# FFN1 of two blocks inside the attention of the last two, its gate by tanh and its products on GpSimd

### What is the reference?

```python
x = x + ln(attention(ln(x)) @ Wo)            # 16 query heads, 4 key heads, causal, head size 16
gate, up = ln(x) @ W1.T, ln(x) @ W3.T        # FFN1: 256 -> 1024
x = x + ln(fwht(silu(gate) * up) @ W2.T)     # fwht: Walsh-Hadamard over 1024
x = x + ln(ln(x) mixed by (Wr + Wc) + bias)  # a 256 x 256 matrix of decays
w = golden_weights(ln(x), Wr)                # 8 experts, weights by a router
x = x + ln(sum_e w[e] * (silu(h @ Wg[e]) * (h @ Wu[e])) @ Wd[e])
```

### What does the change do?

Of the four blocks' FFN1, blocks 0 and 1 (`NE = 2`) are computed by items `fg`, `fu`, `fh`, `fd` placed in steps 8 to 15 of the attention, one unit for each 128 hidden columns, through the bank `misc`. Silu is written out: GpSimd forms `(g*u/2) * tanh(g/2) + g*u/2`; ScalarE gives tanh, a copy of the gate, half of up, and the high part; VectorE no longer multiplies there. The down sums of a block come in two halves, the first copied out, the second added. Preparation of weights is moved to earlier steps (weights of FFN1 from steps 5 to 9 to steps 1 to 4; W2 from 10 to 13 to 5 and 6). The second stage keeps 16 units of FFN1 (`NU0 = (NB - NE) * C0`), and its list is dealt anew.

```diff
+NE = 2
+NU0 = (NB - NE) * C0
+def early_ffn():
+    places = {}
+    def unit(b, c, s, i):
+        places.setdefault(s, []).extend([(i, ("fg", b, c)), (i + 1, ("fu", b, c)), (i + 7, ("fh", b, c))])
+    def down(b, half, s, i):
+        places.setdefault(s, []).extend([(i + 2 * c, ("fd", b, half, c)) for c in range(KC)])
+    for c, (s, i) in enumerate(((8, 15), (9, 5), (9, 14), (10, 4), (10, 13), (11, 5), (11, 13), (12, 17))):
+        unit(0, c, s, i)
+    down(0, 0, 10, 15)
+    down(0, 1, 12, 26)
+    for c, (s, i) in enumerate(((13, 4), (13, 11), (13, 18), (14, 3), (14, 9), (14, 18), (15, 4), (15, 11))):
+        unit(1, c, s, i)
+    down(1, 0, 14, 11)
+    down(1, 1, 15, 20)
...
-        if s == 3:
-            at(1, ("decay",))
-        if s in (5, 6, 7, 9):
-            at(2, ("prep13", (5, 6, 7, 9).index(s)))
-        if s in (10, 12):
-            at(2, ("hadamard", (s - 10) // 2))
-        if s in (11, 13):
-            at(5, ("w2T", (s - 11) // 2, 0))
+        if s == 0:
+            at(7, ("decay",))
+        if s in (1, 2, 3, 4):
+            at(1, ("prep13", s - 1))
+        if s in (5, 6):
+            at(3, ("hadamard", s - 5))
+            at(12, ("w2T", s - 5, 0))
...
     # GpSimd
+            if kind == "fu":
+                pool.wait_ge(S["misc_drained"], misc_no[it] + 1)
+                link(g.tensor_tensor(early_u[:], early_g, early_u[:], ALU.mult))
+                link(g.tensor_tensor(early_t, early_t, early_u[:], ALU.mult))
+                g.tensor_tensor(early_u[:], early_u[:], early_t, ALU.add).then_inc(S["early_h"], 1)
+            elif kind == "fh":
+                pool.wait_ge(S["early_hi"], n + 1)
+                hi, lo = early_hid[c % len(early_hid)]
+                g.tensor_tensor(lo[:], early_u[:], hi[:].bitcast(F32), ALU.subtract).then_inc(S["early_lo"], 1)
...
     # ScalarE
+                elif kind == "fg":
+                    n = early_no[("fu",) + it[1:]]
+                    if n:
+                        act.wait_ge(S["early_h"], n)
+                    cp(early_g, misc)
+                    nc.scalar.activation(early_t, misc, ACT.Tanh, scale=0.5).then_inc(S["misc_drained"], 1)
+                elif kind == "fu":
+                    n = early_no[it]
+                    if n:
+                        act.wait_ge(S["early_lo"], n)
+                    nc.scalar.activation(early_u[:], misc, ACT.Copy, scale=0.5).then_inc(S["misc_drained"], 1)
+                elif kind == "fh":
+                    act.wait_ge(S["early_h"], C0 * b + c + 1)
+                    cp(early_hid[c % len(early_hid)][0][:], early_u[:]).then_inc(S["early_hi"], 1)
+                elif kind == "fd" and it[2] == 0:
+                    cp(early_y[it[1]][:, it[3], :], misc).then_inc(S["misc_drained"], 1)
...
     # TensorE
+                elif kind in ("fg", "fu"):
+                    for c in range(KC):
+                        whi, wlo = (w[:, c, P * u:P * (u + 1)] for w in w13[kind == "fu"])
+                        mm(misc, whi, XE[:, c, :], start=(c == 0), stop=False)
+                        m = mm(misc, wlo, XE[:, c, :], start=False, stop=(c == KC - 1))
+                    m.then_inc(S["misc_full"], 1)
+                elif kind == "fd":
+                    for j, (hi, lo) in enumerate(early_hid):
+                        whi, wlo = (w[:, first + j, P * c:P * (c + 1)] for w in w2)
+                        mm(misc, whi, hi[:], start=(j == 0), stop=False)
+                        mm(misc, whi, lo[:], start=False, stop=False)
+                        m = mm(misc, wlo, hi[:], start=False, stop=(j == len(early_hid) - 1))
+                    m.then_inc(S["misc_full"], 1)
...
     # second stage: a unit waits until its block's routing has been issued
+        b, u = divmod(n - NU0, UB)
+        while 0 <= b < NB and (u == 0 and ("x3T", b) not in plan or u == 1 and ("rows", b, 0) not in plan):
+            run_slot()
```

More of the change, by code:

```diff
@@ L46 @@
 C0 = H0 // P
+EARLY_GAP = 328
 E = 8
@@ L71 @@
 LEAD = 4
-NU0 = NB * C0
+NE = 2
+NU0 = (NB - NE) * C0
 UB = E * FC
@@ L95, in exp_tiles @@
             for h in range(R // hs) for kt in range(TB * qb + TB) for pr in range(h, h + hs // 2)]
+def early_ffn():
[12 more added lines that the diff above has]
+    down(1, 1, 15, 20)
+    return places
 def attention_plan():
@@ L125, in attention_plan @@
     later = []
+    early = early_ffn()
     issue_maxima(2)
@@ L148, in attention_plan @@
             at(8, ("ln_stats", ("post", qb - 1)))
-            at(10, ("ln_apply", ("post", qb - 1)), ("x1", qb - 1))
+            at(11, ("ln_apply", ("post", qb - 1)), ("x1", qb - 1))
         if qb + 1 < NB:
@@ L164, in attention_plan @@
             at(4, ln(3)[1])
-        if s == 3:
-            at(1, ("decay",))
-        if s in (5, 6, 7, 9):
-            at(2, ("prep13", (5, 6, 7, 9).index(s)))
-        if s in (10, 12):
-            at(2, ("hadamard", (s - 10) // 2))
-        if s in (11, 13):
-            at(5, ("w2T", (s - 11) // 2, 0))
-            at(9, ("w2T", (s - 11) // 2, 1))
+        if s == 0:
[5 more added lines that the diff above has]
+            at(12, ("w2T", s - 5, 0))
+            at(15, ("w2T", s - 5, 1))
+        if s == 6:
+            at(1, ("ln_stats", ("ffn", 0)))
+            at(5, ("ln_apply", ("ffn", 0)))
+        if s == 7:
+            at(4, ("x1T", 0))
+        if s == 9:
+            at(8, ("ln_stats", ("ffn", 1)))
+            at(12, ("ln_apply", ("ffn", 1)))
+        if s == 12:
+            at(22, ("x1T", 1))
+        if s == 13:
+            at(20, ("ln_stats", ("ffn", 2)))
+            at(24, ("ln_apply", ("ffn", 2)))
         if s == 14:
-            at(6, ("ln_stats", ("ffn", 0)))
-            at(8, ("ln_apply", ("ffn", 0)))
-            at(11, ("x1T", 0))
+            at(27, ("x1T", 2))
+        for i, it in early.get(s, ()):
+            at(i, it)
         for i in range(n):
@@ L212, in ffn_plan @@
     STATS = 2
-    APPLY = 3
+    APPLY = 2
     SPLIT = 2
-    WEIGHTS = 3
+    WEIGHTS = 2
     VECTOR_COST = {"lsf": 18, "lsm": 18, "lsd": 30, "lse": 18, "lsz": 18, "lfm": 13, "lfe": 13, "add": 11,
@@ L219, in ffn_plan @@
     VECTOR_SLOT = 22
-    NEXT_ROUTE = 5
-    FIRST_ROUTE = 19
-    SPLITS = {C0 + 4 * e: ("split_gu", e) for e in range(E - 2)}
+    NEXT_ROUTE = (NU0 + 1, NU0 + UB, NU0 + 2 * UB - 1)
+    SPLITS = {5 + 2 * e: ("split_gu", e) for e in range(E - 2)}
     SPLITS.update({NU0: ("split_dn", 0), NU0 + 3: ("split_dn", 1), NU0 + 5: ("split_gu", E - 2),
@@ L229, in ffn_plan @@
     holder = None
+    urgent = None
     def after_ffn(b):
-        return [([("evac", b)], 1), ([("yT", b)], 1), ([("ls", ("f", b))], STATS),
-                ([("lf", ("f", b))], 1), ([("add", ("f", b))], 1)]
+        return ([([("evac", b)], 1)] if b >= NE else []) + [
+            ([("yT", b)], 1), ([("ls", ("f", b))], STATS), ([("lf", ("f", b))], 1), ([("add", ("f", b))], 1)]
     def mixing(b):
@@ L255, in run_slot @@
     def run_slot():
-        nonlocal slot, holder
+        nonlocal slot, holder, urgent
         load = 0
@@ L261, in run_slot @@
             if slot < ch[0] or kind in TAKE and holder not in (None, ch):
+                continue
+            if kind == "yT" and ch[1][0][0][0][1] > 1 and urgent in chains:
                 continue
@@ L268, in run_slot @@
             plan.extend(items)
+            if kind == "gate":
+                urgent = [slot + 1, after_ffn(0) + mixing(0) + before_experts(0)]
+                chains.insert(0, urgent)
+                chains.append([slot + 12, after_ffn(1)])
             what = items[0][1][0] if kind == "lf" else ""
@@ L277, in run_slot @@
         slot += 1
-    chains.append([1, [([it], 1) for it in LAST_BLOCK] + [([("gate",)], 1)] + rows(1)])
+    chains.append([1, [([it], 1) for it in LAST_BLOCK] + [([("gate",)], 1)] + rows(NB - 1)])
     for n in range(NU + 2):
[L281 to L285, removed]
+        b, u = divmod(n - NU0, UB)
+        while 0 <= b < NB and (u == 0 and ("x3T", b) not in plan or u == 1 and ("rows", b, 0) not in plan):
+            run_slot()
+        if n in NEXT_ROUTE:
+            b = NEXT_ROUTE.index(n) + 1
+            chains.insert(0, [slot, mixing(b) + before_experts(b)])
         if NU0 + UB < n < NU and (n - NU0) % UB == 1:
@@ L296, in ffn_plan @@
             if k < NU0 and k % C0 == C0 - 1:
[L297 to L301, removed]
+                b = NE + k // C0
+                parts = after_ffn(b)
+                chains.append([0, parts[0:1]])
+                chains.append([slot + (0 if b < NB - 1 else 12), parts[1:]])
             elif k >= NU0 and (k - NU0) % UB == UB - 1:
@@ L323, in sandwich_kernel @@
     exp_no = index_of(plan1, ("exp",))
-    misc_no = index_of(plan1 + LAST_BLOCK, ("xT", "qkv", "kT", "qT", "qmT", "oT", "aT", "y", "w2T", "x1T"))
+    misc_no = index_of(plan1 + LAST_BLOCK, ("xT", "qkv", "kT", "qT", "qmT", "oT", "aT", "y", "w2T", "x1T",
+                                             "fg", "fu", "fd"))
```

(93 more changed lines are left out.)

### Where does the old version spend its time?

How to read it: one execution, slowest core, us unless ns; L and a number is a source line. 1 busy time by engine, 2 the same in 40 slices (tenths; PEclk the granted TensorE clock), 3 DMA queues, 4 the chain that set the end, 5 groups by cost and what they waited for, 6 DMA issues and landing times.

```text
span 924.5 us, 13795 instructions
## 1 busy us (share of the span) xinstructions
PE 754.1 (82%) x5252; PEld 473.9 (51%) x5252; DVE 625.2 (68%) x1150; ACT 516.7 (56%) x727; POOL 399.2 (43%) x445
## 2 busy tenths in 40 slices
PE   1577777677877677877788998899989999999994
PEld 0333333232322222222236876688778778778883
DVE  7788797989979989898606556667764574452211
ACT  1356587657877667777893644445534433443322
POOL 4103577108810313000003665467567666756763
PEclk9889799989979989899999998999999999999998
DMA  3001100100010000100000010031111011011000
GB/s 102 23 2 24 46 1 10 61 1 1 24 24 25 1 1 1 46 1 1 1 1 1 24 46 23 0 138 46 46 47 46 23 46 46 23 47 46 23 0 23
DMA packets 20785, 25.30 MB, mean 27 GB/s; under 512 B 3280, under 2 KB 19152, under 8 KB 19696
## 3 DMA queue, kind: packets, MB, share of 16 engines
q1 hardware_dynamic: 20720, 24.43, 8.4%
HBM read 20.17 MB, written 2.16 MB: 24 GB/s over the span
## 4 chain that ended last, share of the span: by engine, by line
PE 45%; DVE 33%; ACT 12%; issue 6%; POOL 3%; DMA 0%; ACTq 0%; POOLq 0%; DVEq 0%
DVE pmax L751 20%; ACT pexp L830 7%; PE pair L1453 5%; PE pair L1455 5%; PE pair L1454 5%; PE pair L1416 3%; PE pair L1418 3%; PE pair L1417 3%; PE pair L956 3%; PE pair L938 3%; PE pair L1447 2%; PE pair L1448 2%; PE tail L976 2%; PE tail L1486 1%; DVE dtmp L701 1%
## 5 line engine op out<-in xcount | busy, mean ns | idle before, releaser
L751 DVE TENSOR_REDUCE pmax<-pair 128x2 f32<-128x1024 f32 (+3 forms) x320 | 325.8, 1060 | 49.8 <-PE pair L938 31.6
L830 ACT ACTIVATE pexp<-pair 128x1024 bf16<-128x1024 f32 (+3 forms) x320 | 278.4, 897 | 94.3 <-PE pair L962 56.7
L1290 DVE TENSOR_TENSOR act<-act,pair 128x512 f32<-128x512 f32 x96 | 65.8, 686 | 186.4 <-ACT act L1203 186.2
L1134 POOL TENSOR_TENSOR hid<-act,hid 128x512 fp32r<-128x512 f32 x96 | 125.4, 1307 | 133.1 <-ACT hid L1175 133.1
L956 PE MATMUL pair<-qmt,kz 64*128 64x512 bf16 (+3 forms) x640 | 122.8, 381 | 48.9 <-DVE pmax L751 43.0
L938 PE MATMUL pair<-kz,qt 64*128 64x512 bf16 (+3 forms) x640 | 122.8, 381 | 46.8 <-ACT pexp L830 24.7
L1175 ACT ACTIVATE hid<-act 128x512 fp32r<-128x512 f32 x96 | 60.5, 630 | 142.9 <-POOL act L1163 120.5
L1163 POOL TENSOR_TENSOR act<-act,wb 128x512 f32<-128x512 f32 x64 | 88.4, 1381 | 46.7 <-DVE act L1290 46.7
L649 POOL TENSOR_TENSOR sdb<-veb,half 128x4 bf16<-128x4 bf16 x12 | 12.3, 1024 | 222.4 <-DVE veb L693 222.4
L1203 ACT ACTIVATE act<-pair 128x512 f32<-128x512 f32 x96 | 57.0, 593 | 69.6 <-PE pair L1455 39.8
L956 PEld LDWEIGHTS pair<-qmt,kz 64*128 64x128 bf16 x640 | 31.5, 95 | 124.9 <-DVE pmax L751 81.5
(11 more groups left out here) (203 smaller groups left out, 1408.0 us busy)
## 6 DMA issues: line engine op xcount, KB each, us to landing
wb<-router_rows SPq DMA_DIRECT2D x8, 1024.0 KB, 4.7
stage<-in_wg SPq DMA_DIRECT2D x8, 256.0 KB, 2.7
stage<-in_wu SPq DMA_DIRECT2D x8, 256.0 KB, 2.9
stage<-in_wd SPq DMA_DIRECT2D x8, 256.0 KB, 5.0
out_x<-x SPq DMA_DIRECT2D x4, 512.0 KB, 2.9
kz<-kstack SPq DMA_DIRECT2D x12, 128.0 KB, 2.4
x<-in_x SPq DMA_DIRECT2D x4, 256.0 KB, 3.4
stage<-in_w1t SPq DMA_DIRECT2D x2, 512.0 KB, 3.9
```

The lines of the kernel that those rows point to most:

```text
L751: nc.vector.tensor_reduce(pmax[s % 2][:, R * t + pr:R * t + pr + 3:2, c], pair[score_no[it] % 3][:, :, 0:w], AX.X, ALU.max).then_inc(S["ma ...
L830: nc.scalar.activation(pexp[n % PEXP][:, :, c0:B], pair[score_no[it] % 3][:, :, c0:B], ACT.Exp, scale=DH ** -0.5).then_inc(S["exp_done"], 1)
L1134: g.tensor_tensor(hid[n % 3][1][:], act_s[n % 3][:], hid[n % 3][0][:].bitcast(F32), ALU.subtract).then_inc(S["lo_done"], 1)
```

### How fast was the old version?

| | |
|---|---|
| median of 3 runs | 928.24 us (927.57 to 930.02) |
| profiled execution: own time, span | 926.36 us, 924.5 us |
| TensorE busy | 754.1 us (82%) |
| VectorE busy | 625.2 us (68%) |
| ScalarE busy | 516.7 us (56%) |
| GpSimd busy | 399.2 us (43%) |
| mean granted TensorE clock | 0.947 |

### What was expected?

It took the attention to be paced by exponentials and maxima sharing three PSUM pairs, and the part behind it by TensorE's matmuls. From 928 us, plus 24 exposed, minus 41 gained, it forecast 911 us, range 893 to 927.

### What happened to the run time?

Slower: a run takes 11.8% more time than it did.

The kernel takes 1037.99 us (1035.6 to 1043.25) against 929.07 us in the same comparison: a ratio of 1.118, 95% interval 1.113 to 1.123. It is 109 us slower. The profiled execution took 1035.60 us, its span is 1033.8 us.

The account below looks back on a forecast made before the run.

Parts of the forecast that it names:

- About half of the inserted 51 us is exposed, 24 us: Attention of the last two blocks: of 51 us of TensorE work inserted there, about 24 us would lengthen the kernel.
- ScalarE's passes, about 38 us: Attention of the last two blocks: four added 128x512 passes a unit, 0.59 us each, raising ScalarE's load to about 246 of 264 us.
- The back part gains about 41 us: FFN1 and experts behind the attention: 51 us of matmuls leave, some 6 and about 4 us are added, gaining about 41 us.
- its bubbles, 21 us, stay: FFN1 stage, 482 to 605 us: the 21 us beyond its 32 units' matmuls would remain after sixteen units leave.
- The weights' preparation, moved earlier: Earlier attention steps: work moved there for GpSimd and ScalarE lands where they have room; no cost entered in the sum.
- The stretch: Attention of the last two blocks, taken as 218 to 482 us: 224 exponentials in 264 us, 1.18 us a round.
- The way to slower: Attention: fillers' round trips stop the rotation entirely, 60 us exposed against 41 gained, ending at 947 us; slower given 0.13.

### Why was the prediction wrong?

The kernel became 109 us slower; 17 us faster was forecast, 929 to about 911. By runs that leave out one part each, the 109 us are: 15 us for the earlier preparation of weights (moved alone: 944.4 us against 929.2), 81 us for the fillers, the sixteen units of FFN1 inside the attention (leaving them out: 957.1 us against 1038.0), and 13 us for the rest (957.1 against 944.4: 8 of it in steps 0 to 7 and 5 in steps 8 to 15, where norms and transposes for FFN1 were put; not tried one by one). The main cause is the fillers, at 81 us. Second to it, there is nothing to pay for them: the part behind the attention, which lost 16 of 32 units of FFN1, got 2.7 us shorter.

- **"About half of the inserted 51 us is exposed, 24 us": failed, the cost was 81 us.** The prediction named ScalarE's passes, about 38 us, but its sum took the cost as half of TensorE's 51 us alone. With one matmul in each filler item, some 42 us of TensorE's time less (184 matmuls of 0.227 us), steps 8 to 15 gave back 26 us, so about half was near for TensorE. What was missing is the cost of the other engines' work beside it: with the passes on ScalarE and GpSimd cut to 64 of 512 columns, which took 19 us off ScalarE's busy time and 61 off GpSimd's, the steps gave back 15 us. With both trims at once they gave back 51 of the 83 us by which they exceeded those without fillers. TensorE fills a pair, VectorE and ScalarE read it, and TensorE waits for the pair; in this loop the added work on one engine was not hidden behind the added work on another. Each trim was run once; steps 0 to 7, which the trims do not touch, took 187 to 190 us in all of these runs.
- **A wait that the prediction did not look for: about 18 us of the 81.** The first unit's products stood on GpSimd behind the rotary embedding of block 3; ScalarE had to copy that unit's result before its next exponential, and ScalarE, TensorE and VectorE stopped for 18 us. No run took this wait alone away; it stayed at 16 us with both trims. The last 16 us or so of the fillers' cost were not taken apart.
- **"The back part gains about 41 us": failed, at the step that its bubbles, 21 us, stay and only some 10 us are added.** The size of the bubbles was about right: TensorE idled 18.9 us there before. But its idle time rose by 38 us, to 56.7, where 10 were forecast, and its busy time fell by 40 us (403.9 to 363.4), not by the 51 us of the matmuls that left; the lower granted clock, 0.95 against 0.98, is worth about 11 us by an estimate from these clocks. So the time only fell from 422.8 to 420.1 us. The units of FFN1 were not only work; they filled TensorE while each block's chain of norms, mixing and routing ran on the other engines. With half of them gone, TensorE waited 19.6 us for norms ahead of transposes (0.5 us before) and 15.4 us for router weights (3.3 us before). With the router left out of the changed kernel, the part falls by 36 us to 383.7 us, and 22 of the 36 are TensorE's idle time; 34.7 us of idle time stay, which no run took apart further. The fillers are not to blame: without them the part still took 423 us. Whether another order would have filled the idle time is open. The list of the second stage was dealt anew with the change, and block 0's chain began at 611.7 us though its FFN1 was done at 444.0; no run tried another list.
- **The weights' preparation, moved earlier, was to land where GpSimd and ScalarE have room, at no cost: failed.** GpSimd's and ScalarE's busy shares were low, but the queue was not free at the point of need: the transform of W2 stood behind the rotary embedding of block 2 on GpSimd, and TensorE stood still for 15.6 us with this move alone. The first eight steps grew from 155 to 182 us and steps 8 to 15 shrank from 284 to 275; the kernel took 15 us longer.
- **The stretch was mis-cut.** The 224 exponentials were put into 218 to 482 us; the 97th of 320, the first of them, starts at 196. The round is 284 / 224 = 1.27 us, not 1.18. It did not decide the outcome.
- **The way to slower**, round trips of the fillers that stop the rotation, was put at 60 us and 947 us in all. Round trips did stop it once, in step 8. But most of the 81 us was not that: trimming the work with every wait kept gave back 51. And the other side of that sum, a gain of 41 us behind the attention, was taken as certain.

### What carries over to other kernels?

Work that a bound engine does between the steps of a latency-bound chain is also cover for that chain: before taking it out, count the chain's time that would stand bare, and subtract it from the gain; then look whether the chain can start earlier. In a loop whose engines hand buffers round, added work can be exposed on each of its engines: price a filler as the sum of the exposed parts, not by one engine's share. Ask of every moved item what stands in front of it in its engine's queue at that moment, and which queue the wait for it will hold; an engine that is 43% busy can still be 17 us late.

### What did the runs show of the hardware?

Some of VectorE's passes from SBUF to SBUF took three times as long beside GpSimd. The four subtract-and-scale passes of the norm ahead of mixing, while GpSimd worked without a break, after:

```profile
634.22 5.19 DVE L1439 TENSOR_SCALAR tok<-x,mvf,rsf 128x256 f32<-128x256 f32 x4 [1.05 <-POOL rsf L1269]
```

```profile
634.16 2.55 POOL L1258 TENSOR_TENSOR hid<-act,hid 128x512 fp32r<-128x512 f32 x2
636.73 1.26 POOL L1295 TENSOR_TENSOR wgate<-stage,wgate 128x512 fp32r<-128x512 f32 x1
637.95 1.31 POOL L1295 TENSOR_TENSOR wup<-stage,wup 128x512 fp32r<-128x512 f32 x1
```

They take 1.3 us each. The fastest of the same operation, with GpSimd idle, takes 399 ns:

```profile
L1439 DVE TENSOR_SCALAR tok<-x,mvf,rsf x32: 399/620/1443, 634.2 to 914.2; 128x256 f32<-128x256 f32 x32
```

TensorE waited 4.6 us for these four, out of the 19.6 us, so part of the bare chain is this. It is not new: before the change the same passes took 0.40 to 1.47 us, but TensorE waited only 0.5 us for them in all. The maxima, which read PSUM, do not show it: 128x1024 takes 1.22 us with GpSimd idle or busy. The Trainium skill ("SBUF — State Buffer", Who interferes with whom) says that `tensor_scalar` may enter a mode that takes the port pair shared with GpSimd, that the loser is blocked for the whole instruction, and that `tensor_reduce` on this chip never contends. The trace agrees on both: 1.3 us, close to one GpSimd pass of 1.26, against 0.40, and no change for the reductions.

With the preparations moved alone, GpSimd worked beside VectorE's rotary embedding of block 1 in step 0, where it was idle before. Four small passes of VectorE took 0.49 us before and 2.63 us then:

```profile
57.55 0.49 DVE L568 TENSOR_TENSOR ktok<-rot 128x64 bf16<-128x64 bf16 x4
```

```profile
59.93 2.63 DVE L567 TENSOR_TENSOR ktok<-rot 128x64 bf16<-128x64 bf16 x4
59.94 2.37 POOL L625 TENSOR_TENSOR w<-stage,w 128x1024 fp32r<-128x1024 f32 x1
```

Of the 27 us that the move cost the first eight steps, step 0 took 6; that these slow passes made all of the 6 is not shown.

After a long wait TensorE ran at its lower clock for a while. Behind the idle time up to 696 us its matmuls start 0.43 us apart from 700.1 to 703.5 us, at a granted clock of 0.50, and 0.227 us apart from 704 us on, at 1.00: the levels of 1.2 and 2.4 GHz.
